# Index work of an expert routing step, cut into sixteen pieces instead of six, in a one-core transformer block

## The diff under test

The index work is cut into 16 pieces, two in each of tiles 1 to 8 instead of two in each of tiles 1 to 3. A piece stands, as before, behind `h_lo` of its unit. The addresses are made for one rank r (the r-th choice of each row) at a time, so there are four groups of four address operations on 16 columns where there was one group on 64; the count of operations goes from 85 to 97. GpSimd writes the lists rank by rank, each as its count is reached. The SyncE queue does the tiles 4 to 9 ahead of its wait for the tables and the loads of the first two experts, instead of behind them. The loops of VectorE and SyncE over these tiles are written out.

```diff
-        addr = sb("addr", [P, NT, K], I32)
+        addr = sb("addr", [P, K, NT], I32)
-        F_ADDR = 43
-        F_TABLE = F_ADDR + 42
+        F_RANK = (31, 39, 54, 69)
+        F_TABLE = 97
...
             for t in range(YR):
                 sp_shared(t, t % 2, True, rows_freed)
+            for t in range(YR, NT - SPLIT_TILES - 2):
+                sp_shared(t, t % 2, True)
             sp.wait_ge(finals_step, F_TABLE)
             load_expert(0)
             load_expert(1)
-            with sp.Fori(2, NT // 2 - 1) as k:
+            with sp.Fori(NT // 2 - SPLIT_TILES // 2 - 1, NT // 2 - 1) as k:
                 for q in range(2):
                     sp_shared(2 * k + q, q, True)
...
-            pool.wait_ge(finals_step, F_ADDR)
-            for t in range(NT):
-                for r in range(K):
-                    pool.indirect_dma_start(out=list_dram, out_offset=bass.IndirectOffsetOnAxis(ap=addr[:, t, r:r + 1], axis=0),
+            for r in range(K):
+                pool.wait_ge(finals_step, F_RANK[r])
+                for t in range(NT):
+                    pool.indirect_dma_start(out=list_dram, out_offset=bass.IndirectOffsetOnAxis(ap=addr[:, r, t:t + 1], axis=0),
                                             in_=entry[:, t, r, :], in_offset=None).then_inc(listed, 16)
...
+            def places(r):
+                step(tt(pick[:], pick_all[:, :, r], pos[:], ALU.mult))
+                step(dve.tensor_reduce(out=slot_f[:, r], in_=pick[:], axis=AX.X, op=ALU.add))
...
+            def addresses(r):
+                step(dve.tensor_copy(slot_i[:, r], slot_f[:, r]))
+                step(dve.tensor_scalar(slot_b[:, r], slot_i[:, r], 7, None, ALU.logical_shift_right))
+                step(dve.tensor_scalar(slot_p[:, r], slot_i[:, r], P - 1, None, ALU.bitwise_and))
+                step(dve.scalar_tensor_tensor(out=addr[:, r], in0=slot_p[:, r], scalar=float(NB), in1=slot_b[:, r], op0=ALU.mult, op1=ALU.add))
...
+            def block_experts():
+                step(dve.memset(block_expert[:, 0:1], -1.0))
+                step(dve.tensor_reduce(out=block_expert[:, 1:NB + 1], in_=block_cmp[:], axis=AX.X, op=ALU.add))
...
+            def block_changes():
+                step(dve.tensor_scalar(block_expert[:, 1:NB + 1], block_expert[:, 1:NB + 1], last_present[:], None, ALU.min))
+                step(dve.tensor_copy(block_expert_i[:], block_expert[:, 1:NB + 1]))
+                step(tt(changes[:, 2], block_expert[:, 1:NB + 1], block_expert[:, 0:NB], ALU.not_equal))
+                step(dve.tensor_scalar(changes[:, 1], block_expert[:, 1:NB + 1], two_before[:], None, ALU.is_le))
+                step(tt(changes[:, 0], changes[:, 2], changes[:, 1], ALU.mult))
...
-            dve_shared(1, 1, True, (finals_totals, blocks_positions))
-            dve_shared(2, 0, True, (slots_01, slots_23))
-            dve_shared(3, 1, True, (experts_order, finals_packed))
-            with dve.Fori(2, NT // 2 - SPLIT_TILES // 2) as k:
-                for q in range(2):
-                    dve_shared(2 * k + q, q, True)
+            dve_shared(1, 1, True, (totals_first, totals_middle_and_totals_last))
+            dve_shared(2, 0, True, (first_blocks_and_positions, places_0_and_addresses_0))
+            dve_shared(3, 1, True, (weights_sum_and_weights_scaled, entries_0_and_addresses_1))
+            dve_shared(4, 0, True, (entries_1_and_present_experts, counts_places_and_block_compare))
+            dve_shared(5, 1, True, (addresses_2_and_entries_2, block_experts_and_block_changes))
+            dve_shared(6, 0, True, (places_3_and_addresses_3, entries_3_and_order_start))
+            dve_shared(7, 1, True, (order_ids_and_order_done, splits_packed_and_packed_experts))
+            dve_shared(8, 0, True, (block_count_and_new_experts, new_packed))
+            dve_shared(9, 1, True)
+            for t in range(10, NT - SPLIT_TILES):
+                dve_shared(t, t % 2, True)
```

More of the change, by code:

```diff
@@ L247, in perceiver_block @@
         slot_f = sb("slot_f", [P, K, NT])
-        slot_i = sb("slot_i", [P, NT, K], I32)
-        slot_b = sb("slot_b", [P, NT, K], I32)
-        slot_p = sb("slot_p", [P, NT, K], I32)
-        addr = sb("addr", [P, NT, K], I32)
+        slot_i = sb("slot_i", [P, K, NT], I32)
+        slot_b = sb("slot_b", [P, K, NT], I32)
+        slot_p = sb("slot_p", [P, K, NT], I32)
+        addr = sb("addr", [P, K, NT], I32)
         entry = sb("entry", [P, NT, K, 2], I32)
@@ L1239, in _, with totals_first @@
             total = psS2[:, 0:NT * E].rearrange("p (t e) -> p t e", t=NT)
-            def finals_totals():
+            def totals_first():
                 dve.wait_ge(route_consts, 12)
@@ L1245, in finals_totals, with totals_shift, totals_middle, totals_last @@
                 step(dve.tensor_copy(run[0][:], total))
[L1246 to L1252, removed]
+                totals_shift(0)
+            def totals_shift(n):
+                d, old, new = 1 << n, run[n % 2], run[1 - n % 2]
+                step(dve.tensor_copy(new[:, 0:d], old[:, 0:d]))
+                step(tt(new[:, d:NT], old[:, d:NT], old[:, 0:NT - d], ALU.add))
+            def totals_middle():
+                totals_shift(1)
+                totals_shift(2)
+            def totals_last():
+                totals_shift(3)
                 step(tt(nb_cmp[:], incl[:, NT - 1, :].unsqueeze(2).to_broadcast([P, E, E]), iota_m[:].unsqueeze(1).to_broadcast([P, E, E]), ALU.is_gt))
                 step(dve.tensor_reduce(out=nblk[:], in_=nb_cmp[:], axis=AX.X, op=ALU.add))
+            def first_blocks():
                 step(tt(nb_cmp[:], lower[:], nblk[:].unsqueeze(1).to_broadcast([P, E, E]), ALU.mult))
                 step(dve.tensor_reduce(out=first_blk[:], in_=nb_cmp[:], axis=AX.X, op=ALU.add))
+            def positions():
                 step(tt(end_blk[:], first_blk[:], nblk[:], ALU.add))
-            def finals_positions():
                 step(tt(pos[:], prefix, incl[:], ALU.add))
@@ L1264, in finals_positions, with places_0, addresses_0, weights_sum @@
                                               in1=pos[:].rearrange("p t e -> p (t e)"), op0=ALU.mult, op1=ALU.add))
+            def places(r):
+                step(tt(pick[:], pick_all[:, :, r], pos[:], ALU.mult))
+                step(dve.tensor_reduce(out=slot_f[:, r], in_=pick[:], axis=AX.X, op=ALU.add))
+            def places_0():
                 step(dve.tensor_scalar(first_blk[:], first_blk[:], float(P), None, ALU.mult))
                 step(tt(pos[:], pos[:], first_blk[:].unsqueeze(1).to_broadcast([P, NT, E]), ALU.add))
-            def finals_weights():
+                places(0)
+            def addresses(r):
[3 more added lines that the diff above has]
+                step(dve.scalar_tensor_tensor(out=addr[:, r], in0=slot_p[:, r], scalar=float(NB), in1=slot_b[:, r], op0=ALU.mult, op1=ALU.add))
+            def addresses_0():
+                addresses(0)
                 step(tt(tw_all[:], sig_all[:], sel_all[:], ALU.mult))
+            def weights_sum():
                 step(dve.tensor_reduce(out=tw_sum[:], in_=tw_all[:], axis=AX.X, op=ALU.add))
@@ L1273, in finals_weights, with entries, weights_scaled, entries_0 @@
                 step(dve.reciprocal(tw_inv[:], tw_sum[:]))
[L1274 to L1279, removed]
+            def entries(r):
                 step(tt(pick[:], pick_all[:, :, r], tw_all[:], ALU.mult))
                 step(dve.tensor_reduce(out=entry[:, :, r, 1].bitcast(F32), in_=pick[:], axis=AX.X, op=ALU.add))
[L1283 to L1292, removed]
+                assert count[0] == F_RANK[r], count
+            def weights_scaled():
+                step(dve.scalar_tensor_tensor(out=tw_all[:], in0=tw_all[:], scalar=WSCALE, in1=tw_inv[:].unsqueeze(2).to_broadcast([P, NT, E]), op0=ALU.mult, op1=ALU.mult))
+            def entries_0():
+                entries(0)
+                places(1)
+            def present_experts():
                 step(dve.tensor_scalar(present[:], nblk[:], 0.0, None, ALU.is_gt))
@@ L1297, in finals_experts, with counts @@
                 step(tt(end_seen[:], end_seen[:], end_blk[:], ALU.add))
+            def counts():
                 step(dve.tensor_reduce(out=n_present[:], in_=present[:], axis=AX.X, op=ALU.add))
@@ L1300, in finals_experts, with block_compare @@
                 step(dve.tensor_scalar(two_before[:], n_present[:], -3.0, None, ALU.add))
+            def block_compare():
                 step(tt(block_cmp[:], iota_b[:].unsqueeze(2).to_broadcast([P, NB, E]), end_seen[:].unsqueeze(1).to_broadcast([P, NB, E]), ALU.is_ge))
+            def block_experts():
                 step(dve.memset(block_expert[:, 0:1], -1.0))
                 step(dve.tensor_reduce(out=block_expert[:, 1:NB + 1], in_=block_cmp[:], axis=AX.X, op=ALU.add))
+            def block_changes():
                 step(dve.tensor_scalar(block_expert[:, 1:NB + 1], block_expert[:, 1:NB + 1], last_present[:], None, ALU.min))
```

(86 more changed lines are left out.)

## What the kernel has to compute

```python
def _moe_forward(hidden_states, ...):
    x = hidden_states.reshape(-1, H)
    tidx, tw = _route(x, router_weight, e_bias)      # K = 4 of E = 16 experts per row
    g = jnp.einsum('th,eih->tei', x, gate_w)
    u = jnp.einsum('th,eih->tei', x, up_w)
    h = jax.nn.silu(g) * u
    yo = jnp.einsum('tei,ehi->teh', h, down_w)
    combine = jnp.zeros((T, E), tw.dtype).at[jnp.arange(T)[:, None], tidx].add(tw)
    routed = jnp.einsum('te,teh->th', combine, yo)
    shared = _mlp(hidden_states.reshape(-1, H), sh_gate_w, sh_up_w, sh_down_w)
    return (routed + shared).reshape(orig_shape)
```

## The kernel as it stood

| | before |
|---|---|
| median of 3 runs | 895.13 us |
| the profiled execution's own time | 895.02 us |
| its span in the trace | 893.4 us |
| granted TensorE clock, mean | 0.974 |
| TensorE (PE) busy | 832.3 us, 93% |
| VectorE (DVE) busy | 437.1 us, 49% |
| GpSimd (POOL) busy | 324.7 us, 36% |
| chain that ended last | PE 86%, DVE 6%, DMA 3%, ACT 2% |

### Profiler output for the unedited kernel

One profiled execution on the slowest core, in us unless ns is written; L12 is line 12 of the kernel. 1 busy time (PEld: TensorE's weight loads), 2 busy tenths in 40 slices (PEclk: granted clock), 3 DMA queues, 4 the chain that ended last, 5 costly groups with the idle time before them and its releaser, 6 DMA issues.

```text
span 893.4 us, 16409 instructions
## 1 busy us (share of the span) xinstructions
PE 832.3 (93%) x3984; PEld 603.9 (68%) x3985; DVE 437.1 (49%) x1158; ACT 353.2 (40%) x768; POOL 324.7 (36%) x434
## 2 busy tenths in 40 slices
PE   5999999999999986856999999999999999999982
PEld 4355655665555655645888778888888888888862
DVE  4454656665556657683333553462347333643351
ACT  2334344434434344111122344463357333643351
POOL 1000000000000000057770235766666666666632
PEclk9999999999999997978899999999999999999997
DMA  9887767777678741105112465788569865786652
GB/s 320 295 296 294 265 247 293 291 296 275 242 283 296 279 141 36 47 25 189 48 48 71 152 211 101 134 228 199 109 114 264 215 126 105 185 239 116 111 125 35
DMA packets 42665, 164.04 MB, mean 184 GB/s; under 512 B 8848, under 2 KB 9104, under 8 KB 35856
## 3 DMA queue, kind: packets, MB, share of 16 engines
q1 hardware_dynamic: 24240, 125.40, 38.8%
q0 software_dynamic: 18400, 38.35, 22.1%
HBM read 131.27 MB, written 32.46 MB: 183 GB/s over the span
## 4 chain that ended last, share of the span: by engine, by line
PE 86%; DVE 6%; DMA 3%; ACT 2%; issue 2%; POOL 1%; SPq 0%; DVEq 0%; ACTq 0%; POOLq 0%
PE psQ L1622 15%; PE psR L1622 15%; PE psO L1622 15%; PE psO L1488 6%; PE psS L1481 6%; PE psR L1474 5%; PE psA L1462 5%; PE psQ L1474 5%; PE psB L1636 2%; PE psB L1462 2%; PE psS L1534 2%; PE psO L1550 2%; PE psS L1519 2%; DMA xraw<-xT_dram 1%; DMA raw<-in_ew_dram 1%
## 5 line engine op out<-in xcount | busy, mean ns | idle before, releaser
L1622 PE MATMUL psQ<-wts,xh 128*128 (+1 forms) x424 | 140.6, 413 | 4.4 <-DVE wts L1108 2.6
L572 POOL TENSOR_TENSOR rstd<-veps,minus_half 128x1 f32<-128x1 f32 x48 | 26.4, 551 | 316.2 <-DVE veps L960 316.2
L1622 PE MATMUL psO<-wts,h_hi_T 128*128 (+1 forms) x420 | 131.1, 394 | 11.0 <-DVE h_lo_T L1094 8.4
L1622 PE MATMUL psR<-wts,xh 128*128 (+1 forms) x416 | 135.4, 407 | 0.7 <-issue 0.7
L634 POOL DMA_INDIRECT out_dram<-acc,idxs x73 | 117.4, 1608 | 36.2 <-POOL idxg L627 20.8
L1094 DVE TENSOR_TENSOR h_lo_T<-psB,h_hi_T 128x256 fp32r<-128x256 f32 x105 | 44.4, 423 | 132.3 <-ACT h_hi_T L824 132.3
L1622 PEld LDWEIGHTS psO<-wts,h_hi_T 128*128 128x128 f32 x420 | 79.1, 189 | 28.7 <-DVE h_lo_T L1094 7.4
L1622 PEld LDWEIGHTS psQ<-wts,xh 128*128 128x128 f32 x424 | 78.6, 195 | 20.1 <-issue 5.4
L1622 PEld LDWEIGHTS psR<-wts,xh 128*128 128x128 f32 x416 | 75.7, 191 | 16.7 <-issue 2.8
L1622 PE MATMUL psQ<-wts,xl 128*128 (+1 forms) x212 | 84.8, 400 | 0.0
L1622 PE MATMUL psO<-wts,h_lo_T 128*128 (+1 forms) x210 | 83.1, 396 | 0.0
(11 more groups left out here) (252 smaller groups left out, 1350.2 us busy)
## 6 DMA issues: line engine op xcount, KB each, us to landing
ctxT_sb<-in_ctxT_dram SPq DMA_DIRECT2D x16, 2048.0 KB, 8.1
ctx_sb<-in_ctx_dram SPq DMA_DIRECT2D x16, 2048.0 KB, 7.7
raw<-in_ew_dram SPq DMA_DIRECT2D x16, 1536.0 KB
acc<-in_x_dram SPq DMA_DIRECT2D x16, 256.0 KB, 8.1
mask_bias<-mask_dram SPq DMA_DIRECT2D x32, 128.0 KB, 2.9
xn_dram<-xn SPq DMA_DIRECT2D x16, 256.0 KB, 6.0
xT_dram<-xT SPq DMA_DIRECT2D x16, 256.0 KB, 2.3
xraw<-xT_dram SPq DMA_DIRECT2D x16, 256.0 KB, 2.6
```

What stands on the lines that cost most here:

```text
L1622: ins = pe.matmul(ps[:], a[:, c], w(c), start=first and k == 0, stop=last and k == 3 * chunks - 1)
```

## Measured

The kernel now needs 1.4% less time.

The changed kernel takes 882.89 us (median of 4 runs, 880.77 to 883.13); the kernel before, 895.42 us (median of 4). The ratio is 0.9855, with a 95% interval of 0.983 to 0.988: 12.5 us less, with an interval of some 10.7 to 15.2 us. The profiled execution took 883.11 us, with a span of 881.4 us instead of 893.4.

A forecast was written before the change was run, and what follows sets the result against it. TensorE was taken to bound the shared stage as long as VectorE delivers h in time. Gain 17.4 − 1.0 − 1.3 = 15.1 us; 895.1 − 15.1 = 880.0 us, range 876.5 to 886.0.

The forecast's parts named there:

- The main cause: Shared stage, tiles 1 to 4: 17.4 us too many from VectorE's long index work, of which 15.1 us would be gained.
- the prefix products: Shared stage, tiles 1 to 4: about 1 us of the 17.4 us excess, which stays.
- what the new pieces overrun: Shared stage: the longest piece exceeds its room by about 0.5 us, all pieces together by about 1.3 us.
- The rooms of 2.0 and 2.7 us per piece: VectorE ahead of each tile's two h: a piece up to 2.0 us in the first place, 2.7 in the second, costs nothing.
- The later loads of the first two experts gain nothing: Load, load, x stands after tile 9 now; x queues behind both expert loads, so the same 9.8 us loss was expected there.
- The size of that x wait: ScalarE waits 9.48 us for x; that tile with the next needs 27.2 us instead of 17.4, and this stays.
- Nothing is lost behind the stage: After the shared stage: lists begin near 387 us, last some 84 us, ahead of their reading near 488; no loss.
- The strongest way to the other side: First routed blocks wait for expert loads moved next to weight splitting in tiles 12 to 15; near 900 us; slower 0.02.

## Afterwards

### Why the prediction was right, and which two terms it missed

The forecast was 880.0 us (876.5 to 886.0), a gain of 15.1 us. Measured are 882.89 us, a gain of 12.5 us, with an interval of 10.7 to 15.2. So the 15.1 us lie just inside that interval, and the shortfall of 2.6 us is hardly more than the spread of the runs; what follows splits it by one profile of each kernel. The gain comes from VectorE's index work, which no longer holds up h, the product that TensorE transposes: TensorE's waits for it fell from 12.5 to 0.6 us.

**The main cause, cutting the index work so that each piece fits VectorE's idle time: right, and its size too.** The forecast took 17.4 us of excess in tiles 1 to 4, of which 1.0 (the prefix products) and 1.3 (what the new pieces overrun) stay. Measured between VectorE's adds of finished tiles to the output rows, the excess over 8.7 us a tile fell from 16.7 to 1.5 us: 15.2 us. (The first add stands behind the prefix products, so this measure leaves them out; they hold TensorE for about 0.7 us in both kernels.) The low clock behind the waits for h went too: the granted clock was 0.83 and 0.79 from 380 to 400 us before, and 1.00 in every stretch of 10 us from 360 to 450 us after. With the operations run together again in tiles 1 to 3, and all else as changed, the kernel took 901.9 us, with 14.2 us of waits for h; so the cutting is worth 19 us on the changed kernel, the twelve added operations included.

**The rooms of 2.0 and 2.7 us per piece, read from a calm tile: right.** A room is VectorE's idle time ahead of h plus the 0.3 us before TensorE asks for it. The longest piece, the reduction of the block table with what follows it, takes 3.2 us; the forecast said it exceeds its room by 0.5 us, and TensorE waited 0.41 us. All pieces together were to overrun by 1.3 us, and the tiles show 1.5.

**The later loads of the first two experts gain nothing, as the x wait only moves: right.** With this part of the change alone the kernel before took 896.6 us against 895.6, a ratio of 1.0007. That x waits because of the expert weights, as the forecast said, is shown by the kernel with each x issued ahead of its expert load: 870.9 us, 12 us less than the changed kernel, at nearly the same traffic. But x does not queue behind both loads. SyncE waits 6.1 us for the first expert's weights to land before it issues the second load, and x is issued behind that, 9.5 us later than with x ahead (452.77 against 443.24 us); only then does it stand in the queue, behind the second load. From the changed kernel, the SyncE issue and what ScalarE waited for:

```profile
452.77 0.33 SPq L490 DMA_DIRECT2D xraw<-xT_dram  x1
...
460.97 0.62 ACT L812 CAST xh<-xraw 128x512 fp32r<-128x512 f32 x1 [10.72 <-DMA xraw<-xT_dram]
```

The load of 256 KB, issued 0.7 us behind one of 1.5 MB, took 8 us to land, where the median of all x loads in the profile of the kernel before is 2.6 us. The Trainium skill, DMA: Bandwidth & Descriptors, Queues, rings and completion order, says that an issuing engine's copies share one ring per DMA engine and that descriptors are taken from it in ring order; the trace agrees for this second part of the delay, 8 us against 2.6.

**The size of that x wait: a small miss.** The forecast kept it as it was. In the profile of the changed kernel its tile took 19.7 us and before 18.5. That is 1.2 us of the missing gain in this profile, but the tile varies as much in other kernels with the wait at the same place (18.3 us with the loads moved alone, 18.5 with the pieces together, 17.4 and 19.3 with nothing but VectorE's program shifted by extra writes at the start), so it counts as spread between profiles and is not shown to be an effect of the change.

**"Nothing is lost behind the stage": this step failed.** It was argued for the list alone, and holds for it: the lists were written until 470 us and read from 490 us on. But from the reading of the list to the end of the kernel the profile shows 391.7 us instead of 389.3, 2.4 more. The kernel before with only the loads moved took 389.0 us there, and the four others with the long VectorE program took 390.3, 390.8, 391.3 and 391.5 (the program shifted by 27 writes, x ahead of the expert loads, the pieces together, the program shifted by 48 writes). Ahead of the first h of the last three blocks VectorE is idle 6.08 us instead of 4.85. TensorE, which had waited long enough itself to hide the 4.85, waits 1.2 us, then 0.6 us more (this second wait stands in the kernel with only the loads moved too, so it does not hang on the 6.08). The twelve gate and up products that follow take 4.6 us instead of 3.6, at the lower clock. The time from the first down product behind the empty blocks to the second gate product behind it was 10.1 and 9.5 us in the two kernels with an idle time of 4.85 us, and 10.2 to 12.2 us in the five with 5.8 us or more. Shown is that the longer idle time comes with the change of the engines' programs, in all five kernels that have it, whether the pieces are spread or not. It lies in the loop over the blocks that these routes leave empty: a round takes 0.84 us instead of 0.65, all of it in the gaps behind its two branches. Why these gaps grew is open: shifting VectorE's program by 27 or 48 instructions changed the idle time by 0.24 us only, and the longer VectorE program and the new GpSimd program were not tried apart.

The account of the profile: 15.2 us from the pieces, less 1.2 at x and 2.4 behind the list, and 0.4 us that the stage began earlier, make 12.0, which is the difference of the spans (893.4 and 881.4).

**The strongest way to the other side did not come.** Expert loads that arrive too late for the splitting of their weights into high and low parts would have shown as waits in tiles 12 to 15. TensorE has no wait for weights there.

### What to carry to other kernels

Side work on an engine that feeds TensorE costs nothing up to the idle time it has between two of its duties plus the slack of the consumer; read that room in an undisturbed iteration (here 2.0 and 2.7 us), cut the work to it, and reckon that a long stall costs its own length and the low clock after it. Look at what else stands in the same queue before moving a large load: here issuing each of two small loads ahead of a large one in the same queue gave 12.0 us, about what the whole change had given (12.5). Look also at what the issuing engine waits for between two loads, since everything behind it in its program waits too. When a program changes this much, look at the end of the kernel too, where sequencers step through empty rounds and TensorE waits for the slowest.

### What the runs showed of the hardware that I had not expected

Empty rounds of a loop are not cheap, and their cost is not fixed. The chain of waits of the changed kernel at that place, with start us, us and what (DVEq is VectorE's sequencer):

```profile
845.05 0.04 DVEq L1561
845.09 0.03 issue
845.12 0.06 DVEq L1561
845.17 0.24 issue
845.41 0.17 DVEq L1561
845.58 0.03 issue
845.61 0.06 DVEq L1562
845.66 0.23 issue
845.89 0.04 DVEq L1561
```

One round takes 0.84 us (845.05 to 845.89), more than half of it in two gaps of 0.24 and 0.23 us behind the two branches (the rows of 0.06 us); five such rounds make 4.2 of the 6.08 us. In the kernel before, the same round took 0.65 us, with gaps of 0.14 us, and the instructions in it lasted as long as here. The Trainium skill, Advanced Engine Details and Errata, Control Flow Timing, states about 51 ns for a branch that is always taken and 108 ns for one that compares; both branches here compare, and each takes 0.29 us with its gap (0.20 in the kernel before), so the measurement decides.

TensorE's clock fell behind its long waits and not behind short ones. In the changed kernel the granted clock was 0.61 from 460 to 470 us, behind a wait of 8.2 us, and single products took 0.63 us there (1.2 GHz) where they take 0.39 at the full clock (2.4 GHz). Around its two waits of 0.2 and 0.4 us for h it stayed at 1.00, in every stretch of 10 us from 390 to 410 us.
